# Graph attention on one core: dense tiles of the graph two back first, then sixteen head tiles, with the dense value products in one job

### What does this kernel compute?

```python
row_zero = all(adj == 0, axis=-1);  adj1 = where(row_zero, 1e-6, adj)
support = (x @ weight).reshape(b, n, 4, 32)                     # four heads
w = leaky(f1[..., None, :] + f2[..., :, None], 0.2)             # [b, h, 512, 512]
masked = einsum('bhik,bkj->bhij', w, adj1)
attn = softmax(where(masked != 0, masked, -inf))                # 0 where masked == 0
y = tanh(einsum('bhij,bhjd->bhid', attn, support) + bias + x @ proj_w.T + proj_b)
x1 = layernorm(x + y)
q, k, v = relu(x1 @ W.T + b)                                    # three weights
h = clip((q @ k.T) * adj, 0, 9e13) - 9e15 * (1 - adj)
out = layernorm(x1 + softmax(h) @ v)
```

### What does the change do?

The dense tiles move to slots 0 to 3 and are those of the graph two back; slots 4 to 19 hold the 16 head tiles. There is one turn more at the end, and turn 1 has no dense tiles. probT has five groups of buffers instead of two: the value products of all four heads become one job in slot 3 of the next turn, with 512 columns for each instruction and the four heads side by side in the rows of headsT; its transposes get a job of their own (slot 5) in the headsT bank. The four dense value products o0 to o3 become one job, o, in slot 7, and their output and statistics follow on VectorE in one piece. x1t, q, k and v move from slots 9 to 12 to slots 16 to 19. The row sums of adj on ScalarE move from slots 2 to 5 to slots 0 to 3, the residual from slot 6 to 10, x1 from slot 7 to 14, cap (now bfloat16, two buffers) from the end of the turn to its start on GpSimd. x_sb is single and loaded for its use in the next turn.

```diff
 LAG_C = LAG_T - 1
-VALUES = {3: -1, 7: 3, 11: 7, 16: 11}
-UNITS = {0: 0, 4: 1, 8: 2, 16: 3}
-DENSE = 12
+DENSE = 0
 RING = 4
 HALVES = 2
-LOGITS = {0: ((2, 0), (2, 1)), 1: ((2, 2), (2, 3)), 6: ((3, 0), (3, 1)), 7: ((3, 2),), 8: ((3, 3),),
-          9: ((H, 0),), 10: ((H, 1),), 11: ((H, 2),), 13: ((H, 3),),
-          15: ((H + 1, 0),), 16: ((H + 1, 1),), 17: ((H + 1, 2),), 18: ((H + 1, 3),)}
-ROUND = {0: (1, 0), 1: (1, 1), 4: (2, 0), 5: (2, 1), 10: (3, 0), 11: (3, 1), 16: (H, 0), 17: (H, 1)}
-EARLY_ROUND = {12: (H, 0), 13: (H, 1)}
-ROWSUMS = {2: (0,), 3: (1,), 4: (2,), 5: (3,)}
-ROW_SCALE = 7
-STATS2 = {17: ("o0", (0,)), 18: ("o1", (1,)), 19: ("o3", (2, 3))}
-WRITE_OUT = 8
+UNITS = {4: 0, 8: 1, 12: 2, 16: 3}
+VALUES = 3
+HEADS = 5
+LOGITS = {4: (2, 0), 5: (2, 1), 6: (2, 2), 7: (2, 3), 8: (3, 0), 9: (3, 1), 10: (3, 2), 11: (3, 3),
+          12: (H, 0), 13: (H, 1), 14: (H, 2), 15: (H, 3),
+          16: (H + 1, 0), 17: (H + 1, 1), 18: (H + 1, 2), 19: (H + 1, 3)}
+ROUND = {0: (1, 0), 1: (1, 1), 8: (2, 0), 9: (2, 1), 12: (3, 0), 13: (3, 1), 16: (H, 0), 17: (H, 1)}
+ROUND_FREE = {1: -1, 2: 7, 3: 11, H: 15}
+ROWSUMS = {0: 0, 1: 1, 2: 2, 3: 3}
+ROW_SCALE = 9
+TANH = 7
+RESIDUAL = 10
+CENTRE = 14
+WRITE_OUT = 15
...
-NEXT_JOBS = {3: "f2", 5: "f1", 7: "sp0", 8: "sp1"}
-PREV_JOBS = {4: "heads", 9: "x1t", 10: "q", 11: "k", 12: "v", 16: "o0", 17: "o1", 18: "o2", 19: "o3"}
...
+NEXT_JOBS = {3: "f2", 8: "f1", 9: "sp0", 10: "sp1"}
+DENSE_JOBS = {7: "o"}
+PREV_JOBS = {16: "x1t", 17: "q", 18: "k", 19: "v"}
+FIRST_JOBS = {0: "f2", 1: "f1", 17: "sp0", 19: "sp1"}
...
-        dense = DENSE <= s < DENSE + NB
-        return self.prev if dense else self.heads
+        return self.dense if s < NB else self.heads
...
     def group(self, s):
-        return (self.p + s // NB) % 2
...
-            def head_values(t, s):
-                h, p = (3, 1 - t.p) if s < 0 else (UNITS[s - s % NB], t.p)
-                pe.wait_ge(s_probT, t.tile(s) + 1)
-                if h == 0 and due(t.g):
-                    pe.wait_ge(s_headsT, t.g)
+            def head_values(t):
+                o = 1 - t.p
+                pe.wait_ge(s_probT, t.tile(-1) + 1)
+                if due(t.g - 1):
+                    pe.wait_ge(s_att, t.g - 1)
                 for b in range(NB):
-                    for i in range(NB):
-                        mm = nc.tensor.matmul(headsT[i * D:(i + 1) * D, h, :], support[p][:, b, h * D:(h + 1) * D],
-                                              probT[t.group(s)][:, i, b * P:(b + 1) * P],
-                                              start=(b == 0), stop=(b == NB - 1), tile_position=(0, i * D))
+                    for h in range(H):
+                        mm = nc.tensor.matmul(headsT[h * D:(h + 1) * D, :], support[o][:, b, h * D:(h + 1) * D],
+                                              probT[h][:, :, b * P:(b + 1) * P],
+                                              start=(b == 0), stop=(b == NB - 1), tile_position=(0, h * D))
                 mm.then_inc(s_value, 1)
...
-                    i = int(name[1])
-                    for b in range(NB):
-                        mm = nc.tensor.matmul(side[:, 0:P], probT[t.group(DENSE)][:, i, b * P:(b + 1) * P], v_sb[:, b, :],
-                                              start=(b == 0), stop=(b == NB - 1))
+                    for i in range(NB):
+                        for b in range(NB):
+                            mm = nc.tensor.matmul(side[:, i * P:(i + 1) * P], probT[H][:, i, b * P:(b + 1) * P],
+                                                  v_sb[:, b, :], start=(b == 0), stop=(b == NB - 1))
                 mm.then_inc(s_side, 1)
...
             for t in turns():
                 for s in range(SLOTS):
-                    if s == DENSE:
-                        for r in t.due_now(s, LAG_T):
-                            flip_tile(t, r)
                     if t.has_tile(s):
-                        if DENSE <= s < DENSE + NB:
+                        if s < NB:
                             dense_scores(t, s, s - DENSE)
                         else:
                             head_scores(t, s, UNITS[s - s % NB], s % NB)
-                    if s in t.job and t.job[s] not in AFTER_FLIPS:
-                        side_job(t, s)
-                    if s != DENSE:
-                        for r in t.due_now(s, LAG_T):
-                            flip_tile(t, r)
-                    if t.job.get(s) in AFTER_FLIPS:
-                        side_job(t, s)
-                    if s in VALUES and t.has_tile(VALUES[s]):
-                        head_values(t, VALUES[s])
+                    for r in t.due_now(s, LAG_T):
+                        flip_tile(t, r)
+                    if s in t.job:
+                        side_job(t, t.job[s])
+                    if s == VALUES and t.prev:
+                        head_values(t)
+                    if s == HEADS and t.prev:
+                        heads_job(t)
...
-                    for unit, b in LOGITS.get(s, ()):
+                    if s in LOGITS:
+                        unit, b = LOGITS[s]
...
                     if t.has_tile(s):
                         exp_tile(t, s)
+                    if s in ROWSUMS and t.next:
+                        b = ROWSUMS[s]
+                        if b == 0:
+                            act.wait_ge(s_adj[q], loads(g + 1, q))
+                            if due(2 * (g + 1)):
+                                act.wait_ge(s_rows, 2 * (g + 1))
+                        if due(NB * (g + 1) + b):
+                            act.wait_ge(s_rowsum, NB * (g + 1) + b)
+                        nc.scalar.activation(scrap[:], adj_sb[q][:, b, :], ACT.Identity,
+                                             accum_out=rowsum[:, b:b + 1]).then_inc(s_rowsum, 1)
+                    if s == VALUES and t.prev:
+                        act.wait_ge(s_value, g)
+                        if due(g - 1):
+                            act.wait_ge(s_heads, g - 1)
+                        nc.scalar.copy(headsT_sb[:], headsT[:]).then_inc(s_headsT, 1)
                     for r in t.due_now(s, LAG_C):
                         copy_flipped(t, r)
...
+            def scale_heads(t):
+                dve.wait_ge(s_heads, t.g)
+                dve.wait_ge(s_recip, 2 * t.g)
+                if due(t.g - 1):
+                    dve.wait_ge(s_pre, t.g - 1)
+                nc.vector.tensor_tensor(att[:].rearrange("p b (h d) -> p b h d", h=H),
+                                        headsT[:].rearrange("p (b h d) -> p b h d", h=H, b=NB),
+                                        head_scale[:].rearrange("p b (h o) -> p b h o", o=1)
+                                        .broadcast_to([P, NB, H, D]), ALU.mult).then_inc(s_att, 1)
+            def dense_out(t):
+                dve.wait_ge(s_side, t.side["o"] + 1)
+                if due(t.g - 2):
+                    dve.wait_ge(s_out, t.g - 2)
+                nc.vector.reciprocal(d_recip[:], d_sums[:]).then_inc(s_dinv, 1)
+                dve.wait_ge(s_dinv, t.g - 1)
+                for i in range(NB):
+                    op = nc.vector.scalar_tensor_tensor(out=y2[:, i, :], in0=side[:, i * P:(i + 1) * P],
+                                                        scalar=d_recip[:, i:i + 1], in1=x1[:, i, :], op0=ALU.mult,
+                                                        op1=ALU.add)
+                op.then_inc(s_side_read, 1)
+                dve.wait_ge(s_side_read, t.side["o"] + 1)
+                row_stats(y2, stats2, mean_var2, s_stats2, t.g - 1, range(NB))
...
-                    dense = DENSE <= s < DENSE + NB
-                    if t.has_tile(s) and not dense:
-                        find_zeros(t, s)
                     if t.has_tile(s):
-                        (mask_dense if dense else mask_head)(t, s)
-                    if t.job.get(s) in VECTOR_JOBS:
-                        side_out(t, t.job[s])
-                    if s > 0 and s in t.round:
+                        if s < NB:
+                            mask_dense(t, s)
+                        else:
+                            find_zeros(t, s)
+                            mask_head(t, s)
+                    if s == HEADS and t.prev:
+                        scale_heads(t)
+                    if s in DENSE_JOBS and t.dense:
+                        dense_out(t)
+                    if s > 0 and s in ROUND:
                         round_at(t, s)
-                    if s == 6 and t.prev:
+                    if s == RESIDUAL and t.prev:
                         residual_sum(t)
...
-                    if s == 7 and t.prev:
+                    if s == CENTRE and t.prev:
                         dve.wait_ge(s_rstd, g)
-                        dve.wait_ge(s_side_read, t.side_base)
+                        if t.dense:
+                            dve.wait_ge(s_side_read, t.side["o"] + 1)
                         centre_x1()
-                    if s == WRITE_OUT and (not t.fixed or g >= 2):
```

(127 more changed lines are left out.)

103 lines of the change are left out of this document (26 added, 77 removed).

### Where does the old version spend its time?

One profiled execution on the slowest core, in us unless ns is written; L12 is line 12 of the kernel. 1 busy time (PEld: TensorE's weight loads), 2 busy tenths in 40 slices (PEclk: granted clock), 3 DMA queues, 4 the chain that ended last, 5 costly groups with the idle time before them and its releaser, 6 DMA issues. The chain is left out here.

```text
span 980.4 us, 19124 instructions
## 1 busy us (share of the span) xinstructions
PE 922.7 (94%) x6608; PEld 718.0 (73%) x6608; DVE 741.4 (76%) x1719; ACT 699.9 (71%) x1505; POOL 514.5 (52%) x342
## 2 busy tenths in 40 slices
PE   0899999999999999999999999999999999999955
PEld 0668787787878778787877878787787878777733
DVE  0666878787787878878787887878788787878744
ACT  2767877778787777878777787877778787776622
POOL 1564654555565455556545555654555565455311
PEclk9999999999999999999999999999999999999977
DMA  4221213120221311023131112313121121200000
GB/s 126 71 62 55 58 44 80 43 55 26 54 69 44 79 44 52 29 52 71 44 79 44 48 32 53 70 44 80 44 47 33 51 72 44 68 1 1 12 12 12
DMA packets 65568, 49.08 MB, mean 50 GB/s; under 512 B 2752, under 2 KB 55232, under 8 KB 65472
## 3 DMA queue, kind: packets, MB, share of 16 engines
q1 hardware_dynamic: 65472, 47.85, 18.7%
HBM read 42.60 MB, written 5.24 MB: 49 GB/s over the span
## 5 line engine op out<-in xcount | busy, mean ns | idle before, releaser
L799 POOL TENSOR_TENSOR w_lo<-w,w_hi 128x1024 fp32r<-128x1024 f32 x128 | 305.6, 2388 | 210.1 <-DVE w_hi L650 210.0
L397 PE MATMUL score<-adj_r,w_hi 128*128 128x512 f32 x1024 | 309.2, 424 | 1.4 <-POOL w_lo L799 1.4
L397 PE MATMUL score<-adj_r,w_lo 128*128 128x512 f32 x1024 | 281.9, 397 | 0.0
L554 ACT COPY probT<-flip 128x512 f32<-128x512 f32 x320 | 183.9, 575 | 131.2 <-PE flip L414 131.2
L614 DVE TENSOR_SCALAR zero_pen<-score 128x512 bf16<-128x512 f32 x256 | 175.9, 687 | 119.0 <-PE score L397 117.3
L543 ACT ACTIVATE prob<-neg_h,neg_max 128x512 f32<-128x512 f32 x256 | 184.4, 720 | 78.7 <-DVE neg_max L624 78.6
L397 PEld LDWEIGHTS score<-adj_r,w_lo 128*128 128x128 f32 x1024 | 193.4, 189 | 47.0
L565 ACT ACTIVATE w<-f_all,f,row_scale 128x512 f32<-128x512 f32 x256 | 202.7, 814 | 13.0 <-DMA f_all<-f_rows_dram 10.8
L397 PEld LDWEIGHTS score<-adj_r,w_hi 128*128 128x128 f32 x1024 | 175.8, 190 | 43.2 <-issue 16.3
L624 DVE CUSTOM_DVE_ANT_0 neg_h<-score,zero_pen 128x512 f32<-128x512 f32 x256 | 177.0, 691 | 33.4 <-DVE zero_pen L614 0.2
L414 PEld LDWEIGHTS flip<-ident,prob 128*128 128x128 f32 x1280 | 155.7, 140 | 62.4 <-issue 27.6
(11 more groups left out here) (64 smaller groups left out, 860.9 us busy)
## 6 DMA issues: line engine op xcount, KB each, us to landing
adj_sb<-in_adj SPq DMA_DIRECT2D x16, 1024.0 KB, 5.3
f_all<-f_rows_dram SPq DMA_DIRECT2D x64, 256.0 KB, 9.8
xT_sb<-in_xT SPq DMA_DIRECT2D x16, 256.0 KB, 2.9
x_sb<-in_x SPq DMA_DIRECT2D x16, 256.0 KB, 6.4
out<-out_sb SPq DMA_DIRECT2D x16, 256.0 KB, 2.4
f_rows_dram<-f_rows SPq DMA_DIRECT2D x16, 64.0 KB, 1.5
wp<-in_w SPq DMA_DIRECT2D x1, 64.0 KB, 1.9
uv_row<-in_v SPq DMA_DIRECT2D x1, 64.0 KB, 3.0
```

The lines of the kernel that those rows point to most:

```text
L397: mm = nc.tensor.matmul(score[s % RING][:], part[:, b, i * P:(i + 1) * P], adj_r[t.p][:, b, :], start=(part is w_hi[k] and b == 0), stop=( ...
L554: nc.scalar.copy(probT[t.group(s)][:, s % NB, :], flip[s % 2][:]).then_inc(s_probT, 1)
L799: nc.gpsimd.tensor_tensor(w_lo[h % 2][:, part, :], w[h % 2][:, part, :], w_hi[h % 2][:, part, :].bitcast(F32), ALU.subtract).then_inc(s_lo, 1)
```

### How long did it take before?

| | |
|---|---|
| time, median of 3 runs | 981.94 us (981.83 to 983.59) |
| profiled execution, its own time | 982.33 us |
| its span | 980.4 us |
| TensorE matmul busy | 922.7 us (94%) |
| VectorE busy | 741.4 us (76%) |
| ScalarE busy | 699.9 us (71%) |
| GpSimd busy | 514.5 us (52%) |
| DMA queue's share of 16 engines | 18.7% |

### Faster or slower?

Slower: a run takes 8.2% more time than it did.

The changed kernel takes 1063.51 us (median, 1060.73 to 1064.99) against 982.33 us for the kernel before in the same comparison: a ratio of 1.082 (95% interval 1.080 to 1.085). The forecast was 1006 us, 974 to 1020.

What follows compares the result with a forecast made beforehand. TensorE was taken to bound the kernel, a turn of 57.2 us being its work. Savings and waits net about +2 us in 14 full turns (+28), ends nearly cancelling; put at +24 as a worst case: 1006 us, range 974 to 1020.

Steps and rivals of the forecast that it cites:

- the wait at slot 16: TensorE waiting for w_lo of head 3: 14.9 us of VectorE and GpSimd work against 12.8, so about 2 us.
- GpSimd's part: GpSimd's chain before slot 16: inverse root 1.4, adj_r 2.7, bias 1.3, two w_lo halves of 2.39; 10.3 us.
- The term mis-sized: VectorE's mask, residual sum and statistics, already late from joined output work, end 4.6 us after the score of slot 10.
- The wait ahead of the values: Joined values in slots 0 to 3 need the last probT copy, queued on ScalarE behind late work: about 1 us.
- The saving: On TensorE, cheaper value products, joined dense products and vanished short waits: together 1.1 to 1.3 us a turn.
- The value products: 2048 records of 128 columns become 512 of 512; fewer starts and weight loads, 4.3 us a graph to about 3.6.
- Joining the dense products: On TensorE, making the four dense products one job saves about 0.2 us.
- The short waits around x1t and q: TensorE's short waits there, about 0.5 us a turn, should go.
- The ends: Missing dense work of turn 1 (-9 us) and the longer tail (about +11) nearly cancel.
- The way to the other side: VectorE's lag absent, GpSimd ahead, TensorE never waits, only savings stay: about 967 us; chance of faster 0.2.

### Why was the prediction wrong?

What bounds the kernel was right: TensorE's own work, plus the waits the new order puts in. Two of three waits were named. The step that failed is the wait at slot 16: it was sized at 2 us and was 3.6, and the half clock that it brings on, 1.9 us a turn, was put at nothing. One more wait, at slot 12, was missed.

**The main cause.** The kernel is 81 us slower mainly because TensorE waits for w_lo of head 3 and runs at half clock behind that wait. Heads 1 and 3 share a buffer of w, and so do heads 0 and 2. In the new order only four head tiles (9.2 us) lie between the last score of head 1 and the first of head 3; in the kernel before, four head tiles, the four dense tiles and their products lay there. In that time VectorE must round w and GpSimd subtract twice (2 x 2.4 us), and GpSimd first did adj_r and the bias sums (about 4.4 us). TensorE waited 63.9 us for w_lo in the run, some 51 of them for head 3. With only adj_r and the bias moved behind w_lo of head 3 the kernel took 1010.8 us instead of 1063.5.

**The wait at slot 16, forecast at 2 us, was 3.6.** The forecast was a sum: VectorE's statistics end 4.6 us after the score of slot 10, then GpSimd needs 10.3 us, 14.9 in all against 12.8 us of TensorE's work. GpSimd's part was close (its terms add to 10.2; measured, 546.1 to 557.2 = 11.1 us). The term mis-sized was VectorE's: that score ended at 539.3 us and the statistics at 546.1, 6.8 us. The forecast gives no terms for its 4.6. The runs show what it lacked: the product of f1 and the row scale, 128x16 elements, had come to stand beside a w_lo of GpSimd and took 2.27 us instead of 0.18. With the product moved to a time when GpSimd is idle the statistics ended 5.3 us after the score, and the kernel took 1034.6 us (ratio 1.052 against 1.082). The residual sum in the same stretch took 1.65 us instead of the 0.66 it takes alone, but it did so in the kernel before too (median 1.67). The measurement agrees with the Trainium skill's page "SBUF — State Buffer", section "SBUF: two separate sides": a VectorE instruction with two SBUF inputs and a GpSimd instruction that reads SBUF exclude each other for the whole instruction. Here the product began 0.17 us after a w_lo of 2.41 us and ended 0.03 us after it.

**The wait at slot 12 was not forecast**: 0.75 us in most turns, up to 1.1, the same late VectorE one head earlier. It is no matter of room: between heads 0 and 2 lay four head tiles before as well. It went when the product was moved.

**The clock was not forecast.** After an idle 3.6 us TensorE ran the next tile at half clock. With matmuls of no use put into the wait the kernel took 1040.2 us, at 0.987 granted clock instead of 0.955: 1.9 us in each full turn, 23 us in all by the times and 25 by the ratios (1.082 and 1.057). Waits of 1.0 to 1.6 us did not bring it on: clock 0.984 in the run with adj_r moved.

**The wait ahead of the values, forecast at 1 us, was 0.7**, for the reason given: the last copy of probT stands in ScalarE's queue behind two row sums of 0.6 us. With the row sums two slots later it went, and 17 us with it.

**The saving was forecast at 1.1 to 1.3 us a turn and is 1.7**: in the version that shows no wait in a turn, it is 55.6 us against 57.3. It is made up otherwise than forecast. The value products gave 0.47 us and not 0.7, since the 4.3 us that the forecast started from is busy time with overlapping records, and 4.04 from start to start. It does not come from fewer starts and weight loads: with the values in pieces of 128 columns again the job took 3.70 us instead of 3.64. Joining the dense products was to save 0.2 us, and their job got no shorter (3.44 us before, 3.49 now). The short waits around x1t and q, 0.5 us, went. The other 0.7 us are spread over small steps between tiles and jobs, and their cause stays open.

**The ends** were forecast nearly to cancel. Without the waits they do. The version with four small moves (the product of f1 and the row scale earlier, adj_r and the bias behind w_lo of head 3, the row sums two slots later, the roundings for head 3 one slot earlier) has a span 15.7 us shorter than the kernel before, and its thirteen full turns are 16.2 us shorter. In the changed kernel the tail grew by 10 us, as forecast (11), but turn 1, whose dense tiles are missing, took 59.7 us (values at 79.38 to 139.05) where that version takes 50.4: waits and half clock ate the 9 us that it was to save.

The sum of a turn, as the mean of the thirteen full turns and from start to start: against the version of 963.5 us, which shows no wait, TensorE loses 0.8 us at slot 12, 3.6 at slot 16, 1.9 to the half clock behind it and 0.8 at the values, 7.1 us; less the 1.7 saved that is 5.4 us. Measured, 62.7 - 57.3 = 5.4 us, where about 2 was forecast.

**The way to the other side** was named with 967 us, if TensorE never waits. The kernel as it stands didn't go it, but two versions of it do: 966.1 us with the four small moves (ratio 0.981), 963.5 us with the dense value job in slot 14 and the row sums in slots 2 to 5 (ratio 0.979, 0.977 to 0.980). The new order is the better one; the places of the small steps in it were not.

### What carries over to other kernels?

When the bounding engine's work is reordered, ask of every buffer that is reused how much of its work now lies between the last read and the next one, and add up what must happen on the other engines in that time, with everything that stands ahead in their queues. Charge VectorE's instructions beside GpSimd's by what rows show of them overlapped, and look for the small ones: a product of 16 elements for each partition waited 2 us here. After each repair read the waits again: one moved to another place twice here, and once a load behind a store in one issuing order was enough for it.

### What did the runs show of the hardware?

- A VectorE product of two small SBUF tensors (128x16) took 0.18 us with GpSimd idle and 2.27 us beside a GpSimd subtraction of 2.4 us; x1 (four instructions of 128x128) took 1.1 us alone and 2.6 to 3.8 us beside w_lo and adj_r. Masks that read a score from PSUM were not slowed (0.66 to 0.69 us throughout).
- A wait of 3.6 us on TensorE was followed by a tile at half clock (3.6 us for a score that takes 2.0), one of 1.4 us was not. Of thirteen waits of 3.2 to 3.5 us, in the run with the product moved, three were not. Two waits of 2.0 and 0.7 us, with a transpose between them, were followed in the turn shown by a job of 5.34 us that takes 3.64. Eight matmuls of 256 columns without use, in the wait of 3.6 us, made the kernel 23 us faster.
- With four column groups working side by side, 128 matmul records of 128 columns took 3.70 us and 32 of 512 columns 3.64 us.
